# Feed-forward, first half: one joined power for LayerNorm and RMS norm, centring on ScalarE, half of the bias on VectorE

## The chip, the core and the metric

The kernel runs on one core of one Trainium2 chip. The metric is the device time of one execution in microseconds, as the median of several runs of the same program; beside the runs there is one profiled execution with its trace. The core has five engines that take their instructions in order, each from a queue of its own: PE (TensorE; PEld is its weight load), DVE (VectorE), ACT (ScalarE), POOL (GpSimd) and SP (DMA queues). They are kept together by semaphores alone.

## The reference

The program is a small decoder of two layers on x with 16 tiles of 128 rows by 256 columns, in float32. Its last part, the one that is changed, is a feed-forward block of two ternary-weight linear layers:

```python
def bitlinear158(x, w, b):
    xq = act_quant(rms_norm(x))        # rows scaled to integers of at most 127
    wq = weight_quant(w)               # weights -1, 0, 1 times one scale
    return jnp.einsum('bsd,od->bso', xq, wq) + b
...
h = silu(bitlinear158(x, w1, b1))      # 256 -> 1024
h = gelu(h)
h = layer_norm(h, ln_g, ln_b)
return bitlinear158(h, w2, b2)         # 1024 -> 256
...
x = x + _L1_ffn_ref(_layernorm(x), ...)
```

`_layernorm(x)` is (x - mean) / sqrt(var + eps) along the row, and `rms_norm` divides again by sqrt(mean of squares + eps), with eps 1e-5 in both.

## The kernel before

The work of the stage is written out as one program per engine. A helper, `pipeline`, calls a step function for t = 0, 1, 2, ... with the tile's buffer u = t mod 2 (a hardware loop in the middle, unrolled steps at both ends); a step touches several tiles at different depths. The feed-forward stage has a first half (`pe_first`, `act_first`, `dve_first`, `pool_first`), which ends with the 128x1024 tile H after the Silu, and a second half (`..._second`), which does Gelu, LayerNorm over 1024 columns, the second quantization and the second product. Names for the instructions of tile t in the first half, with their lines:

- DVE: bn_stats and bn_aggr (L208, L211), xn = (x - mean) * rstd (L228), the row's largest absolute value (L1531), `largest` (L1450), its reciprocal `inverse` (L1456), `q32`, the row times its factor plus a magic number that rounds (L1548), and `diag`, the identity times a row scale (L1551).
- POOL, all 128x1 but the last: var + eps (L216) and its power -0.5 (L219) for LayerNorm; mean square + eps (L1435), its power -0.5 (L1439) and that times 127 (L1442); `factor` (L1464), `inv_unscale` (L1467), `unscale` (L1473); and `x_bias`, which adds the last bias to the residual tile, 128x256 (L1564).
- ACT: the sum of squares of xn (L1485), a small copy that spaces out a wait (L1495), two Silu of 128x512 from PSUM with the row scale `unscale` (L1497), and the copy of the transposed integers as bf16 (`qT`, L1502).
- PE: two transposes of q32 (L1510), two bias products, diag times b1, each 128x512 in float32 (L1518), and four bf16 products 128x512 (L1523).

In step t PE does the transposes of tile t, then bias and products of tile t-1; DVE works on `largest`, `inverse` and `q32` of tile t, statistics of t+2, and xn and abs of t+1; ACT does squares of t+1, Silu of t-2 and qT of t; POOL does the factors of t, LayerNorm's root of t+2, the RMS root of t+1, then `unscale` and `x_bias` of t. The first tiles are prepared by `start` beside the end of the memory attention, which runs before; DVE's step 0 comes behind that stage's last write to x.

`unscale` of tile t waits until the Silu of tile t-2 has read the buffer, and `factor` of t+1 stands behind it on POOL:

```python
def pool_first(pool, t, u, i):
    if there(t):
        pool_factors(pool, t, u, 0)
    if there(t + 2):
        front_rstd(pool, f, t + 2, u)
    if there(t + 1):
        pool_rms(pool, t + 1, 1 - u, 0)
    if there(t):
        pool_unscale(pool, t, u, 0, (s["silu"], 2 * (t - 1)))
        ...                                        # x_bias of t
```

In the second half ACT does Gelu (L1573), the variance (L1577), the sum of squares (L1606) and two copies (L1581); DVE takes off the mean (L1629), scales by the root (`ln`, L1641), finds the largest (L1651), quantizes (L1656) and adds to x (L1635); POOL does the small columns (mean L1662 and L1665, root L1669 and L1672).

Of the kernel before, what the change touches and what calls it, by code (L numbers as in the profile page):

```python
# [8 lines left out]
P = 128  # L9
NB = 16  # L10
# [74 lines left out]
def build(nc, a, out, stages=6):  # L85

    ctx = ExitStack()
    with ctx:
# [33 lines left out]
        powers = sb("powers", 7)  # L122
# [1213 lines left out]
        def feed_forward(x_ready, before):  # L1336
# [12 lines left out]
                "var", "eps2", "rstd", "centred", "ln", "y_ps", "x_bias", "x_new")}  # L1349
# [21 lines left out]
                powers[:, k:k + 1] for k in range(7))  # L1371

# [58 lines left out]
            def pool_rms(pool, t, u, k):  # L1431
                n = NB * k + t
                pool.wait_ge(s["squares"], n + 1)
                wait(pool, s["rms"], n - 1)
                pool.tensor_tensor(ms_eps[u], ms[u], c_eps, ALU.add).then_inc(s["eps"], 1)  # L1435
# [6 lines left out]
                pool.tensor_tensor(rms127[u], rms[u], c_127, ALU.mult).then_inc(s["rms127"], 1)  # L1442
# [37 lines left out]
            def act_squares(act, t, u):  # L1480
                act.wait_ge(f.xn, f.base + t + 1)
                wait(act, s["eps"], t - 1)
                wait(act, s["squares"], t)

                act.activation(xn_all[:, 3072:3072 + D], slot2(xn, u, D), ACT.Square, scale=D ** -0.5,  # L1485
                               accum_out=ms[u]).then_inc(s["squares"], 1)

            def act_first(act, t, u, i):
                if there(t + 1):
                    act_squares(act, t + 1, 1 - u)  # L1490
                if there(t - 2):
                    act.wait_ge(s["h_ps"], 2 * (t - 1))
                    act.wait_ge(s["factor"], 3 * (t - 1))
                    wait(act, s["silu"], 2 * (t - 2))
                    act.copy(tick_act, c_eps)  # L1495
                    for j in range(2):
                        act.activation(H[:, ds((t - 2) * INNER + j * 512, 512)], HB[u][j],  # L1497
                                       ACT.Silu, scale=unscale[u]).then_inc(s["silu"], 1)
                if there(t):
                    act.wait_ge(s["qT_ps"], t + 1)  # L1500
                    wait(act, s["h_ps"], 2 * (t - 1))
                    act.activation(qT[u][:, 0:D], TB[u][:, 0:D], ACT.Identity, bias=c_nmagic  # L1502
                                   ).then_inc(s["qT"], 1)

            def pe_first(pe, t, u, i):
# [7 lines left out]
                if there(t - 1):  # L1513
# [423 lines left out]
```

## Time and profile before

| what | us |
|---|---|
| median of 3 runs | 770.20 |
| lowest and highest run | 769.21 and 771.85 |
| profiled execution, its own time | 765.48 |
| its span in the profile | 763.6 |

Over the span PE is busy 83%, DVE 71%, ACT 50% and POOL 43%. The first half of the feed-forward takes the span from about 605 to 665 us, the second half from there to 763.6. The rows further below are lines of the profile's timeline (start, duration, engine, line, operation, output<-inputs, shape, count, and in brackets how long the engine had been idle and what released it), of its windows (busy time of each engine in a stretch, and PEclk, the granted TensorE clock as a share of 2.4 GHz), and of its groups by form.

### The profile page before, as it was taken

How to read it: one execution, taken by the hardware profiler on the slowest of the kernel's cores; microseconds unless marked ns; L12 is line 12 of the kernel's file. 1: busy time of each engine (PE TensorE's matmuls, PEld its weight loads, DVE VectorE, ACT ScalarE, POOL GpSimd, SP SyncE). 2: the span in 40 equal slices, each digit the busy share in tenths (PEclk: the TensorE clock that was granted, in tenths of full speed). 3: DMA queues.
4: the chain of work that ended last, by engine and by line, in shares of the span. 5: the costliest groups of instructions: out<-in, count | busy, mean ns of one | idle time of the engine just before them, and what ended most of it. 6: DMA issues, size and time to landing. Idle time of an engine off the chain costs nothing. (4 is left out here: it accounts for less than half of the span.)

```text
span 763.6 us, 15646 instructions
## 1 busy us (share of the span) xinstructions
PE 634.6 (83%) x4418; PEld 453.0 (59%) x4419; DVE 544.2 (71%) x1180; ACT 385.6 (50%) x829; POOL 329.3 (43%) x642
## 2 busy tenths in 40 slices
PE   4999999969999799798998678999997489715665
PEld 3788888854444375476776567877786333314444
DVE  4789888856999865333223788999995556379995
ACT  2677777750000033143331456777775256679993
POOL 1223222254767333611113453333332478468883
PEclk9999999999999879989999889999998599956666
DMA  8904100001322000274531130000000000000011
GB/s 302 412 7 134 57 0 0 1 1 27 53 46 52 14 1 20 105 228 132 158 103 55 41 126 2 3 1 0 0 1 1 0 1 0 0 1 0 5 50 55
DMA packets 27337, 41.93 MB, mean 55 GB/s; under 512 B 3520, under 2 KB 22608, under 8 KB 26400
## 3 DMA queue, kind: packets, MB, share of 16 engines
q1 hardware_dynamic: 23808, 31.14, 13.4%
q0 software_dynamic: 3488, 10.28, 3.8%
q8 instruction: 22, 0.36, 0.2%
q14 instruction: 19, 0.16, 0.1%
HBM read 31.15 MB, written 10.26 MB: 54 GB/s over the span
## 5 line engine op out<-in xcount | busy, mean ns | idle before, releaser
L216 POOL TENSOR_TENSOR var_eps<-mv,powers 128x1 f32<-128x1 f32 x96 | 19.8, 206 | 229.5 <-DVE mv L211 229.2
L450 ACT COPY wide<-ps 128x512 f32<-128x512 f32 x128 | 75.2, 587 | 37.6 <-PE ps L307 37.2
L523 DVE TENSOR_REDUCE work<-ps 128x8 f32<-128x1024 f32 x64 | 78.0, 1219 | 15.0 <-PE ps L299 14.9
L676 PE MATMUL ps<-ctxT,small 128*128 128x512 f32 x192 | 83.7, 595 | 1.1 <-ACT xnT_all L652 0.8
L307 PE MATMUL ps<-ident,work 128*128 128x128 f32 x512 | 80.1, 279 | 3.5 <-ACT wide L450 3.5
L526 DVE TENSOR_TENSOR work<-ps,work 128x1024 f32<-128x1024 f32 x64 | 78.4, 1225 | 5.3 <-DVE work L523 0.2
L445 ACT ACTIVATE work<-work 128x1024 f32<-128x1024 f32 x64 | 67.8, 1059 | 15.1 <-DVE work L526 14.6
L715 POOL TENSOR_TENSOR ctxT<-xn_all 128x1024 f32 (+1 forms) x32 | 60.0, 1895 | 24.1 <-PE ps L676 24.1
L307 PEld LDWEIGHTS ps<-ident,work 128*128 128x128 f32 x512 | 59.0, 142 | 15.8 <-issue 11.3
L676 PEld LDWEIGHTS ps<-ctxT,small 128*128 128x128 f32 x192 | 36.2, 191 | 46.6 <-issue 43.3
L219 POOL TENSOR_TENSOR rstd<-var_eps,powers 128x1 f32<-128x1 f32 x96 | 55.3, 576 | 7.5
L1073 DVE TENSOR_TENSOR work<-work,ps 128x256 f32<-128x256 f32 x23 | 9.7, 421 | 59.0 <-ACT work L1067 59.0
L335 PE MATMUL ps<-xnT,w_qkv 128*128 128x128 f32 x256 | 38.9, 300 | 12.8 <-DVE work L526 11.3
L1083 POOL DMA_DIRECT2D sorted_y<-work x23 | 13.0, 565 | 77.3 <-DVE work L1078 77.3
L1039 PE MATMUL ps<-wide,work 128*128 x184 | 45.5, 392 | 0.0
L1621 PE MATMUL ps<-ident,work 128*128 128x128 f32 x128 | 27.3, 384 | 21.5 <-issue 17.3
L1614 PE MATMUL ps<-xnT_all,work 128*128 128x256 bf16 x128 | 23.5, 346 | 25.2 <-ACT work L1581 25.2
L208 DVE BATCH_NORM_STATS2 bn<-x 128x6 f32<-128x256 f32 (+1 forms) x96 | 40.4, 421 | 4.0 <-DMA x<-in_x 2.8
L335 PEld LDWEIGHTS ps<-xnT,w_qkv 128*128 128x128 f32 x256 | 34.3, 208 | 15.1 <-issue 13.3
L739 DVE TENSOR_TENSOR ctx_sb<-ps,xnT_all 128x1024 f32<-128x1024 f32 x32 | 38.9, 1216 | 4.9 <-DVEq L754 4.6
L747 DVE TENSOR_REDUCE wide<-ctx_sb 128x1024 f32 x32 | 39.0, 1220 | 4.5
L1154 ACT COPY tick_act<-powers 128x1 f32<-128x1 f32 x1 | 0.2, 191 | 81.2 <-DVE wide L747 81.2
(190 smaller groups left out, 1531.4 us busy)
## 6 DMA issues: line engine op xcount, KB each, us to landing
wide<-in_expert_gu SPq DMA_DIRECT2D x1, 4096.0 KB, 21.3
small<-hank SPq DMA_DIRECT2D x32, 128.0 KB, 3.7
sorted_x<-small POOLq DMA_DIRECT2D x1, 2944.0 KB, 11.9
work<-sorted_x SPq DMA_DIRECT2D x23, 128.0 KB, 2.1
sorted_y<-work POOLq DMA_DIRECT2D x23, 128.0 KB, 2.4
xn_all<-in_ctx_rev_t SPq DMA_DIRECT2D x1, 2048.0 KB, 10.9
wide<-in_expert_d SPq DMA_DIRECT2D x1, 2048.0 KB, 25.6
xn_all<-in_ffn_w SPq DMA_DIRECT2D x2, 1024.0 KB, 6.9
```

Source lines behind the costliest of these rows:

```text
L208: dve.bn_stats(slot2(f.bn_buf, u, 6), tile_of(x, t)).then_inc(f.bn_done, 1)
L219: pool.tensor_tensor(f.rstd_v[u], f.var_eps[u], powers[:, 0:1], ALU.pow).then_inc(f.rstd, 1)
L307: mm = pe.transpose(T[:, h * P:(h + 1) * P], prob[r][:, h * P:(h + 1) * P], ident)
L335: mm = pe.matmul(Q[:, j * P:(j + 1) * P], w[:, c, j * P:(j + 1) * P], xT(c), start=(c == 0), stop=(c == KT - 1), skip_group_check=True)
L445: act.activation(prob2[g], prob2[g], ACT.Exp, scale=ATT_SCALE).then_inc(s["exp"], 1)
L450: act.copy(probT[r], T).then_inc(s["pT"], 1)
L523: dve.tensor_reduce(m, S2[g], AX.X, ALU.max).then_inc(s["mx"], 1)
L526: dve.tensor_tensor(prob2[g].rearrange("p (h k) -> p h k", k=P), S2[g], m.unsqueeze(2).broadcast_to([P, 2 * GH, P]), ALU.subtract).then_in ...
L676: mm = pe.matmul(ps[4 * u + o], toep[u][:, c, lt * P:(lt + 1) * P], kv[u][:, c, half * 512:(half + 1) * 512], start=(c == 1 - lt), stop=(c ...
L715: pool.tensor_tensor(kv[u][:, c, :].rearrange("p (b i j) -> p b i j", i=CD, j=CD), chan.unsqueeze(3).broadcast_to([P, NB, CD, CD]), chan.u ...
L747: dve.tensor_reduce(dst[:, :, ds(h * CD, CD)], prod[lt].rearrange("p (b j i) -> p b j i", i=CD, j=CD), AX.X, ALU.add).then_inc(s["sum"], 1)
L1039: mm = pe.matmul(ps[2 * k + u][:, 0:NI], xsT[u][:, c * P:(c + 1) * P], w_ex_gu[:, c, ds(expert * (2 * NI) + k * NI, NI)], start=(c == 0), ...
```

## The change

- LayerNorm's power and RMS norm's are one: with v the row's variance, 1 / sqrt(v(1 + eps) + eps^2) is the product of both scales. POOL makes v times (1 + eps), plus eps squared, then the power; L216, L219 and ScalarE's pass for the squares (L1485) are gone, also for the first tiles.
- xn is now mean - x, made by ScalarE (`Identity`, scale -1, bias mean; 128x256), in place of L228 on DVE; the sign is put right by -127.
- Only the lower half of b1 is added by PE. The upper half goes through DVE: one scalar_tensor_tensor of 128x512, PSUM times `unscale` plus b1, to SBUF (`h_bias`), after which ScalarE does the upper Silu from SBUF.
- The order within a step is another: on DVE `largest`, `inverse`, statistics of t+2, `h_bias` of t-2, `q32` and `diag` of t, abs of t+1; on ACT lower Silu of t-2, qT of t, centring of t+2, upper Silu of t-2.
- `x_bias` is no longer done per tile: four adds of four tiles each (128x1024, the bias broadcast), two on POOL behind its last step of the first half and two behind the first root of the second half.
- ACT does the Gelu of tile 1 before the variance of tile 0.

```diff
             def pool_rms(pool, t, u, k):
+                if k == 0:
+                    pool.wait_ge(f.stats, f.base + t + 1)
+                    wait(pool, s["eps"], n - 1)
+                    pool.tensor_tensor(ms[u], f.var[u], c_1eps, ALU.mult).then_inc(s["squares"], 1)
...
             def act_first(act, t, u, i):
-                if there(t + 1):
-                    act_squares(act, t + 1, 1 - u)
                 if there(t - 2):
...
-                    for j in range(2):
-                        act.activation(H[:, ds((t - 2) * INNER + j * 512, 512)], HB[u][j],
-                                       ACT.Silu, scale=unscale[u]).then_inc(s["silu"], 1)
+                    act.activation(H[:, ds((t - 2) * INNER, 512)], HB[u][0],
+                                   ACT.Silu, scale=unscale[u]).then_inc(s["silu"], 1)
                 if there(t):
...
+                    if there(t + 2):
+                        act.wait_ge(f.stats, f.base + t + 3)
+                        act.wait_ge(s["rounded"], t + 1)
+                        act.wait_ge(s["abs"], t + 1)
                     act.activation(qT[u][:, 0:D], TB[u][:, 0:D], ACT.Identity, bias=c_nmagic
                                    ).then_inc(s["qT"], 1)
+                if there(t + 2):
+                    act.activation(slot2(xn, u, D), tile_of(x, t + 2), ACT.Identity, bias=f.mean[u],
+                                   scale=-1.0).then_inc(f.xn, 1)
+                if there(t - 2):
+                    upper = H[:, ds((t - 2) * INNER + 512, 512)]
+                    act.wait_ge(s["h_bias"], t - 1)
+                    act.activation(upper, upper, ACT.Silu).then_inc(s["silu"], 1)
...
-                    for j in range(2):
-                        pe.matmul(HB[1 - u][j], diag[1 - u], b1[:, j * 512:(j + 1) * 512],
-                                  start=True, stop=False)
+                    pe.matmul(HB[1 - u][0], diag[1 - u], b1[:, 0:512], start=True, stop=False)
...
             def dve_first(dve, t, u, i):
                 if there(t):
                     dve_largest(dve, t, u, 0)
+                    dve_inverse(dve, t, u, 0)
                 if there(t + 2):
-                    front_stats(dve, f, t + 2, u)
-                if there(t):
-                    dve_inverse(dve, t, u, 0)
-                if there(t + 1):
-                    front_xn(dve, f, t + 1, 1 - u, [(s["squares"], t), (s["rounded"], t), (s["abs"], t)])
-                    dve_abs(dve, t + 1, 1 - u)
+                    ffn_stats(dve, t + 2, u)
+                if there(t - 2):
+                    dve.wait_ge(s["h_ps"], 2 * (t - 1))
+                    dve.wait_ge(s["factor"], 3 * (t - 1))
+                    dve.scalar_tensor_tensor(H[:, ds((t - 2) * INNER + 512, 512)], HB[u][1], unscale[u],
+                                             b1[:, 512:1024], ALU.mult, ALU.add
+                                             ).then_inc(s["h_bias"], 1)
...
+                if there(t + 1):
+                    dve_abs(dve, t + 1, 1 - u)
...
             def pool_first(pool, t, u, i):
                 if there(t):
                     pool_factors(pool, t, u, 0)
-                if there(t + 2):
-                    front_rstd(pool, f, t + 2, u)
                 if there(t + 1):
                     pool_rms(pool, t + 1, 1 - u, 0)
                 if there(t):
                     pool_unscale(pool, t, u, 0, (s["silu"], 2 * (t - 1)))
-                    pool.wait_ge(f.xn, f.base + t + 1)
-                    pool.tensor_tensor(tile_of(x, t), tile_of(x, t), row_bias[:, 2 * D:3 * D],
-                                       ALU.add).then_inc(s["x_bias"], 1)
+
+            def pool_x_bias(pool, first):
+                tiles = x[:, first * D:(first + 4) * D].rearrange("p (t d) -> p t d", d=D)
+                bias2 = row_bias[:, 2 * D:3 * D].unsqueeze(1).broadcast_to([P, 4, D])
+                pool.tensor_tensor(tiles, tiles, bias2, ALU.add).then_inc(s["x_bias"], 4)
...
             def scalar(act):
...
                 act_gelu(act, 0, 0)
+                act_gelu(act, 1, 1)
                 act.wait_ge(s["mean"], 2)
                 act.wait_ge(s["squares"], NB)
                 act_var(act, 0, 0)
-                act_gelu(act, 1, 1)
+                act.wait_ge(s["var"], 1)
...
             def gpsimd(pool):
                 pipeline(pool, lambda t, u, i: pool_first(pool, t, u, i), 2, 0)
                 pool.wait_ge(f.xn, f.base + NB)
+                pool_x_bias(pool, 0)
+                pool_x_bias(pool, 4)
                 pool_mean(pool, 0, 0)
+                pool_mean(pool, 1, 1)
                 pool_rstd(pool, 0, 0)
-                pool_mean(pool, 1, 1)
+                pool_x_bias(pool, 8)
+                pool_x_bias(pool, 12)
```

## Rows read from the trace of the kernel before

**Rows 1.** Windows: length, busy us (count) of PE, PEld, DVE, ACT, POOL; PEclk, DMA, GB/s.

```profile
430.00:440.00 10.00, 6.54 (x54) 5.15 (x55) 9.67 (x17) 7.86 (x11) 4.29 (x6) 1.00 0.12 32
634.00:644.00 10.00, 8.78 (x31) 3.57 (x30) 6.60 (x27) 6.65 (x19) 8.81 (x28) 1.00 0.00 0
700.00:720.00 20.00, 12.37 (x64) 9.21 (x64) 19.47 (x33) 18.62 (x41) 16.03 (x34) 0.67 0.00 0
```

**Rows 2.** Groups by form over the whole span: operations that go.

```profile
L219 POOL TENSOR_TENSOR rstd<-var_eps,powers 128x1 f32<-128x1 f32 x96 | 55.3, 576 | 7.5
...
L1485 ACT ACTIVATE xn_all<-xn 128x256 f32<-128x256 f32 x16 | 6.7, 417 | 16.6 <-DVE xn L228 16.4
```

**Rows 3.** Timeline of PE and DVE in the steady first half, two steps.

```profile
638.69 1.03 PE L1523 MATMUL ps<-xnT_all,work 128*128 128x512 bf16 x4
...
639.76 0.28 DVE L1551 TENSOR_SCALAR work<-ident,ffn_cols 128x128 f32<-128x128 f32 x1 [0.18 <-PE ps L1523]
...
642.78 0.34 DVE L1548 TENSOR_SCALAR work<-xn,ffn_cols 128x256 f32<-128x256 f32 x1
...
643.04 0.28 DVE L1551 TENSOR_SCALAR work<-ident,ffn_cols 128x128 f32<-128x128 f32 x1
...
643.26 0.43 PE L1510 MATMUL ps<-ident,work 128*128 128x128 f32 x2 [0.61 <-DVE work L1548]
...
643.53 1.88 PE L1518 MATMUL ps<-xn_all,work 128*128 128x512 f32 x4
...
645.25 1.03 PE L1523 MATMUL ps<-xnT_all,work 128*128 128x512 bf16 x4
...
646.04 0.34 DVE L1548 TENSOR_SCALAR work<-xn,ffn_cols 128x256 f32<-128x256 f32 x1
...
646.44 0.44 PE L1510 MATMUL ps<-ident,work 128*128 128x128 f32 x2 [0.16 <-DVE work L1548]
```

**Rows 4.** Groups by form over the whole span: operations near the added ones, DVE and POOL.

```profile
L949 DVE TENSOR_TENSOR work<-work,ps 128x512 f32 x4 | 2.8, 689 | 10.0 <-PE ps L919 5.1 <-ACT work L942 4.9
...
L1635 DVE SCALAR_TENSOR_TENSOR x<-ps,ffn_cols,x 128x256 f32 x12 | 5.8, 479 | 0.0
L1564 POOL TENSOR_TENSOR x<-x,row_bias 128x256 f32 x10 | 7.2, 725 | 0.1
L715 POOL TENSOR_TENSOR ctxT<-xn_all 128x1024 f32 x28 | 52.4, 1892 | 24.1 <-PE ps L676 24.1
```

**Rows 5.** Timeline of DVE: `q32` of tile 3 and of tile 15.

```profile
619.28 0.35 DVE L1548 TENSOR_SCALAR work<-xn,ffn_cols 128x256 f32<-128x256 f32 x1 [2.19 <-POOL ffn_cols L1467]
...
658.68 0.35 DVE L1548 TENSOR_SCALAR work<-xn,ffn_cols 128x256 f32<-128x256 f32 x1 [1.54 <-POOL ffn_cols L1467]
```

**Rows 6.** Timeline of the first half's start: bias and products of tile 0, `unscale` of tile 2.

```profile
610.57 3.62 PE L1518 MATMUL ps<-xn_all,work 128*128 128x512 f32 x4
...
613.99 1.23 PE L1523 MATMUL ps<-xnT_all,work 128*128 128x512 bf16 x4
...
615.45 1.28 ACT L1497 ACT_TABLE_LOAD   x1
...
618.09 0.19 POOL L1473 TENSOR_TENSOR ffn_cols<-ffn_cols,small 128x1 f32<-128x1 f32 x1 [3.45 <-ACT wide L1497]
```

**Rows 7.** Timeline of the second half's first steps: Gelu 0, variance 0, root 0, `ln` 1.

```profile
667.53 1.06 ACT L1573 ACTIVATE wide<-wide 128x1024 f32<-128x1024 f32 x1
...
669.31 1.15 ACT L1577 ACTIVATE work<-wide,ffn_cols 128x1024 f32<-128x1024 f32 x1 [0.63 <-POOL ffn_cols L1665]
...
670.90 1.40 POOL L1672 TENSOR_TENSOR ffn_cols<-ffn_cols,powers 128x1 f32<-128x1 f32 x1
...
676.82 1.28 DVE L1641 SCALAR_TENSOR_TENSOR wide<-wide,ffn_cols,xn_all 128x1024 f32<-128x1024 f32 x1 [0.44 <-POOL ffn_cols L1672]
```

**Rows 8.** Timeline: an `x_bias` on POOL and an xn on DVE that meet.

```profile
651.36 0.72 POOL L1564 TENSOR_TENSOR x<-x,row_bias 128x256 f32 x1
...
651.71 0.52 DVE L228 TENSOR_SCALAR xn<-x,mv,rstd 128x256 f32 x1
```

More of the change, by code:

```diff
@@ L1348, in feed_forward @@
                 "factor", "rounded", "diag", "qT_ps", "qT", "h_ps", "silu", "gelu", "mean",
-                "var", "eps2", "rstd", "centred", "ln", "y_ps", "x_bias", "x_new")}
+                "var", "eps2", "rstd", "centred", "ln", "y_ps", "x_bias", "x_new", "h_bias")}
             w32 = [xn_all[:, 0:2048], xn_all[:, 2048:4096]]
@@ L1371, in feed_forward @@
                 powers[:, k:k + 1] for k in range(7))
+            c_1eps, c_eps2, c_n127 = (powers[:, k:k + 1] for k in range(7, 10))
             def sync(sp):
@@ L1432, in pool_rms @@
                 n = NB * k + t
+                if k == 0:
+                    pool.wait_ge(f.stats, f.base + t + 1)
+                    wait(pool, s["eps"], n - 1)
+                    pool.tensor_tensor(ms[u], f.var[u], c_1eps, ALU.mult).then_inc(s["squares"], 1)
                 pool.wait_ge(s["squares"], n + 1)
                 wait(pool, s["rms"], n - 1)
-                pool.tensor_tensor(ms_eps[u], ms[u], c_eps, ALU.add).then_inc(s["eps"], 1)
+                pool.tensor_tensor(ms_eps[u], ms[u], c_eps2 if k == 0 else c_eps, ALU.add
+                                   ).then_inc(s["eps"], 1)
                 pool.wait_ge(s["eps"], n + 1)
@@ L1441, in pool_rms @@
                 wait(pool, s["factor"], made(k, t - 1))
[L1442 removed]
+                pool.tensor_tensor(rms127[u], rms[u], c_n127 if k == 0 else c_127, ALU.mult
+                                   ).then_inc(s["rms127"], 1)
             def dve_largest(dve, t, u, k):
@@ L1478, in feed_forward, with ffn_stats, act_apart @@
             HB = [[ps[1], ps[2]], [ps[3], ps[4]]]
[L1480 to L1486, printed above, removed]
+            def ffn_stats(dve, t, u):
+                wait(dve, f.xn, f.base + t - 1)
+                wait(dve, s["squares"], t - 1)
+                front_stats(dve, f, t, u)
+            def act_apart(act, t, u):
+                act.wait_ge(f.stats, f.base + t + 1)
+                wait(act, s["rounded"], t - 1)
+                wait(act, s["abs"], t - 1)
+                act.activation(slot2(xn, u, D), tile_of(x, t), ACT.Identity, bias=f.mean[u], scale=-1.0
+                               ).then_inc(f.xn, 1)
             def act_first(act, t, u, i):
-                if there(t + 1):
-                    act_squares(act, t + 1, 1 - u)
                 if there(t - 2):
@@ L1523, in pe_first @@
                             mm = pe.matmul(HB[1 - u][j], qT[1 - u][:, c * P:(c + 1) * P],
-                                           wq[0][:, c, j * 512:(j + 1) * 512], start=False,
-                                           stop=(c == KT - 1))
+                                           wq[0][:, c, j * 512:(j + 1) * 512],
+                                           start=(j == 1 and c == 0), stop=(c == KT - 1))
                         mm.then_inc(s["h_ps"], 1)
@@ L1917, in layouts @@
         "of_head": np.stack([(np.arange(P) // HD) % 2 == e for e in range(2)], 1).astype(np.float32),
-        "powers": np.tile(np.float32([-0.5, EPS, 127, MAGIC, -MAGIC, 1 / INNER, -INNER ** -0.5]), (P, 1)),
+        "powers": np.tile(np.float32([-0.5, EPS, 127, MAGIC, -MAGIC, 1 / INNER, -INNER ** -0.5,
+                                      1 + EPS, EPS * EPS, -127]), (P, 1)),
         "slot_iota": np.tile(np.concatenate([np.arange(NS), NE - np.arange(NE),
```

15 lines of the change are left out of this document (6 added, 9 removed).

## The prediction

> **What bounds the kernel now.** I read the windows first, then the timeline of the first half step by step, then its start and its end. The even stretch of the first half takes (658.68 - 619.28) / 12 = 3.28 us a tile [rows 5]. There POOL is busy 8.81 of 10 us and PE 8.78 [rows 1]; DVE and ACT have a third of their time free. So POOL's list of small operations and PE's products bind together. PE's step has 1.72 us of float32 bias, 643.53 to 645.25 [rows 3], as much as transposes and bf16 products together. The first tiles are slower: PE starts at 1.2 GHz, the four bias products take 3.62 us instead of 1.88 [rows 3, 6], ScalarE loads the Silu table behind the first product, and `q32` of tile 3 waits on POOL behind `unscale`, which waited 3.45 us for the first Silu [rows 5, 6]. In the second half DVE is busy 19.47 of 20 us [rows 1]: what the first half gains or loses reaches the end as the shift of DVE's work there, so I follow the change to `ln` of tile 1 at 676.82 [rows 7] and take that shift for the whole.
>
> **The even stretch.** POOL loses LayerNorm's root and its eps (0.58 and about 0.2), ACT the squares (0.42) [rows 2], POOL also `x_bias` (0.73) [rows 4]; PE loses half the bias, 0.86. Counted engine by engine, every one would fit in 2.6 us a tile. But the new order makes a ring. `h_bias` of t-2 stands ahead of `q32` of t on DVE, and waits for all products of t-2; PE does these behind the transposes of t-1, which wait for `q32` of t-1. Round the ring, from rows 3: `q32` to transposes 0.44 (0.48 in one step, 0.40 in the next); to the bias 0.27; half bias 0.86; products 1.03; their end to DVE's start 0.04 (639.72 to 639.76); `h_bias`; back at `q32`. `h_bias` was never run. Below, 0.69 for a two-input operation of that shape from PSUM; above, 0.96, twice the 0.48 of the same operation on half the shape [rows 4]. 256 columns more at the 1.04 ns that lie between 0.48 and the 1.28 of `ln` [rows 4, 7] give 0.75. DVE's neighbours overlap by 0.08 (0.34 long, next start after 0.26) [rows 3]: 0.67. The ring is 3.31 us, bounds 3.25 and 3.52. Against 3.28 it is **+0.3 us** over 12 steps (-0.4 to +2.9). Centring on ACT (0.42 as the pass that goes, same shape [rows 2]), abs and the statistics lie inside the ring's waits: DVE's work a step is 6.60 / 3.05 steps = 2.16 [rows 1], less an xn, plus 0.75, some 2.5. If that cover went, DVE's 2.5 would be the next bound, still below the ring.
>
> **The start.** Between `q32` of tile 0 and of tile 1 the squares and the root of tile 2 ahead of the RMS root fall away, and xn: 0.58 + 0.2 + 0.42 and its accumulator's read, about 1.6 together (bounds 0.6 and 2.0). The bias of tile 0 is halved at the slow clock, (613.99 - 610.57) / 2 = 1.7 less [rows 6]. The products of tile 0 start at 610.7 and take 1.9 at 1.2 GHz, to 612.6 instead of 615.2. So the table load ends at 614.1, not 616.7. From there to `unscale` two Silu took 1.36; now qT and centring, 0.45 each, stand between them: `unscale` at 616.35. To `q32` of tile 3 it was another 1.19 with 0.73 of `x_bias` in it; now 0.46: 616.8 instead of 619.28, **-2.5 us**.
>
> **The end of the half.** Behind the last transposes PE has two tiles' bias and products and nothing else: two halves of bias less, **-1.7 us**. The upper Silu comes behind `h_bias`, which is done while the lower one runs; I take 0.1 for it. The first Gelu moves from 667.53 to 663.7, a lead of 3.8.
>
> **The wide adds.** 16 adds of 0.73 become four of 128x1024. Bounds: 1.89 for a POOL operation of that shape, 2.90 for four times 0.725 [rows 4]. I take 2.32: 0.19, a 128x1 operation [rows 6], plus four times the rest of 0.725. The Trainium skill's GPSIMD Engine Reference, section on elementwise cycle accounting, gives 4497 ns for a two-input add of 2048 columns, an estimate of 2.25 here; by that the sum below would be -0.6. The first two lie beside the last Silu, the table load and the first Gelu, some 6 us, and cost nothing; if they ran over, the mean of tile 0 would be late. The other two stand on POOL between the root of tile 0 and that of tile 1, and that is on the path. Where an add and a DVE operation met before, DVE's was done only 0.15 us behind the add's end (652.23 and 652.08), and took 0.52, against 0.34 for another of its shape [rows 3, 8]: DVE was held. The Trainium skill's page SBUF — State Buffer, section SBUF: two separate sides, calls the pair of ports that VectorE and GpSimd share an exclusive lock, held for the whole instruction. The row agrees, and by that rule this change pays for its wide adds; were it not so, rival 1 would hold.
>
> Worked out: Gelu of 0 and 1 (1.06 each [rows 7]) from 663.7 to 665.8, the mean of tile 0 beside the second. Variance at 665.8; the root comes 2.99 later as before (669.31 to 672.30), 668.8. First wide add to 671.1, holding `ln` of tile 0, which then needs 1.1, to 672.2; second add behind it to 674.5, holding the mean's subtraction of tile 1 to 675.6; root of tile 1 about 0.75 (0.19 and 0.58 [rows 2, 6]), and `ln` of tile 1 at 676.35 instead of 676.82: **-0.5 us** in all. With adds of 1.89 it is -1.3, with 2.90 +0.7.
>
> **The sum.** -2.5 + 0.3 - 1.7 + 0.1 = -3.8 at the Gelu, of which 3.3 are given back by the two adds. Against the profiled execution's own 765.48 that is 765.0; that execution lies 4.7 below the median, and I put the difference on the median: 769.7 us. I call under 0.3% (2.3 us) no change, about what a measurement of this kernel can tell.
>
> **Rivals.**
> 1. The adds don't hold DVE. Then `ln` of 0 and the subtraction of 1 run beside them, and only POOL's order counts: both adds end at 668.8 + 4.64 = 673.4, root at 674.2, a lead of 2.6; with 1.89 each, 3.5. About 767.2. For it: it needs nothing but cheaper adds; against it: rows 8. 0.22.
> 2. The ring doesn't bind, because products of t-2 end earlier than the order says. Then DVE's 2.5 us set the step: 12 x 0.78 = 9.4 less, 760.3. Against it: PE takes instructions in order, and each wait is in the code. 0.06.
> 3. TensorE's clock falls, slower. PE works 2.16 of 3.31 us, not 3.03 of 3.28, and idles 1.1 in each step. A step at 1.2 GHz costs 0.85 more for the bias, 0.87 for the products, 0.2 for the transposes: 1.95. In the second half, where PE does short groups between waits, the granted clock is 0.67 on average; against it, another stretch had PE busy 6.54 of 10 at 1.00 [rows 1]. It decides from two slow steps beyond the start: -0.5 + 3.9 = +3.4, 773.6; half of the steps slow would give +11. The Trainium skill's TensorE: Matmul & The Clock Gate, section HAM oscillation, tells of loops whose waits throttle the clock again in every round; by it this rival would hold, and rows 1 show both cases. 0.22.
> 4. No change as forecast, through the give-back: 0.47; the last 0.03 are spread over both ends.
>
> **Numbers.** Faster by over 0.3%: rivals 1 and 2 and part of the rest, 0.30. Within: 0.47. Slower: 0.23. The range takes in the cheap adds without holding on one side and three slow steps on the other (-0.5 + 5.9): 765.2 to 775.0; beyond it lie rival 2 and a clock that goes on falling. The likeliest case's own range is 768.0 to 772.4.
>
> **What would show it.** In the changed profile: `q32` of tile 3 near 616.8 by the span's clock; 3.3 us between `q32` of successive tiles, with DVE released into `h_bias` by PE's products and PE into the transposes by `q32`; `h_bias` near 0.75; the first Gelu near 663.7; four wide adds near 2.3, the third with an `ln` beside it that lasts over 3 us; `ln` of tile 1 near 676.3. I am wrong on the ring if a step takes under 3.1 us, on the adds if `ln` of tile 0 keeps 1.28, on the start if the slow clock lasts beyond tile 1.

## The result and the profile after

The changed kernel takes 772.64 us (median of 20 runs, 769.34 to 775.30), the kernel before 770.20 (20 runs beside them, 766.23 to 775.75). The ratio is 1.0029, 95% interval 1.0015 to 1.0043: slower by 1.2 to 3.3 us. The forecast was 769.7, 0.5 us faster.

The profiled execution took 775.04 us of its own, span 772.6. Of the 9.0 us between the two spans 6.1 lie ahead of `largest` of tile 0, nearly all of that stretch in stages that the change does not touch. It starts at 605.06 before (610.22 in a second profile of the kernel before, so the first was an early one) and here at

```profile
611.18 0.20 DVE L1459 TENSOR_SCALAR ffn_cols<-ffn_cols 128x1 f32<-128x1 f32 x1
```

So every time below that is called "relative" is counted from this instruction of its own profile. The lines have moved: bias L1539, products L1543, transposes L1532, half bias (`h_bias`) L1564, `q32` L1571, `unscale` L1482, Gelu L1598, mean taken off L1654, `ln` L1666, root of the second half L1697, wide adds L1590.

Windows of the even stretch and of the second half (columns as in [rows 1]):

```profile
640.00:650.00 10.00, 6.12 (x24) 2.42 (x23) 7.40 (x28) 6.19 (x15) 5.07 (x21) 1.00 0.00 0
706.00:726.00 20.00, 12.70 (x64) 9.46 (x63) 19.46 (x33) 18.79 (x41) 16.84 (x37) 0.67 0.00 0
```

POOL fell from 8.81 to 5.07 us in 10 and PE from 8.78 to 6.12: the work did go, yet no engine is busy even 75% of the time. The timeline of DVE: `q32` of tiles 3 and 15 [rows 5].

```profile
624.22 0.34 DVE L1571 TENSOR_SCALAR work<-xn,ffn_cols 128x256 f32<-128x256 f32 x1
...
665.17 0.34 DVE L1571 TENSOR_SCALAR work<-xn,ffn_cols 128x256 f32<-128x256 f32 x1
```

(665.17 - 624.22) / 12 = 3.41 us a tile, where it was 3.28. One step of PE, DVE and POOL shows why [rows 3]:

```profile
637.96 0.34 DVE L1571 TENSOR_SCALAR work<-xn,ffn_cols 128x256 f32<-128x256 f32 x1
...
638.36 0.44 PE L1532 MATMUL ps<-ident,work 128*128 128x128 f32 x2 [1.23 <-DVE work L1571]
...
638.63 1.02 PE L1539 MATMUL ps<-xn_all,work 128*128 128x512 f32 x2
...
639.49 1.03 PE L1543 MATMUL ps<-xnT_all,work 128*128 128x512 bf16 x4
...
640.46 0.19 POOL L1482 TENSOR_TENSOR ffn_cols<-ffn_cols,small 128x1 f32<-128x1 f32 x1 [1.40 <-ACT wide L1525]
640.70 0.75 DVE L1564 SCALAR_TENSOR_TENSOR wide<-ps,ffn_cols,xn_all 128x512 f32 x1 [0.39 <-POOL ffn_cols L1482]
...
641.37 0.34 DVE L1571 TENSOR_SCALAR work<-xn,ffn_cols 128x256 f32<-128x256 f32 x1
```

This is the ring: 0.40 + 0.27 + 0.86 + 1.03, then 0.18 from the products' end (640.52) to `h_bias` (640.70), then 0.67. PE waits 1.2 to 1.3 us for DVE in each step. The one part that is longer than forecast is the 0.18 (0.16 in every second step of the loop).

The start, on PE, with `unscale` of tile 2 on POOL and `h_bias` of tile 1 on DVE [rows 6]:

```profile
614.89 1.92 PE L1539 MATMUL ps<-xn_all,work 128*128 128x512 f32 x2
617.03 1.49 PE L1543 MATMUL ps<-xnT_all,work 128*128 128x512 bf16 x3 [0.22 <-issue]
619.62 0.69 PE L1532 MATMUL ps<-ident,work 128*128 128x128 f32 x2 [1.10 <-DVE work L1571]
620.10 1.92 PE L1539 MATMUL ps<-xn_all,work 128*128 128x512 f32 x2
621.81 1.70 PE L1543 MATMUL ps<-xnT_all,work 128*128 128x512 bf16 x4
...
622.09 0.19 POOL L1482 TENSOR_TENSOR ffn_cols<-ffn_cols,small 128x1 f32<-128x1 f32 x1 [4.80 <-ACT wide L1525]
...
623.55 0.75 DVE L1564 SCALAR_TENSOR_TENSOR wide<-ps,ffn_cols,xn_all 128x512 f32<-128x512 f32 x1 [2.36 <-PE ps L1543]
```

Tile 0's bias takes 1.92 instead of 3.62, as planned; but PE now pauses 1.10 us behind its products, and bias and products of tile 1 still run at the slow clock (1.92 and 1.70; 1.02 and 1.03 in the next step).

The second half's first steps [rows 7], from all engines but PE:

```profile
672.22 1.06 ACT L1598 ACTIVATE wide<-wide 128x1024 f32<-128x1024 f32 x1
...
675.89 1.40 POOL L1697 TENSOR_TENSOR ffn_cols<-ffn_cols,powers 128x1 f32<-128x1 f32 x1
...
677.26 5.63 POOL L1590 TENSOR_TENSOR x<-x,row_bias 128x1024 f32<-128x1024 f32 x2
677.32 3.36 DVE L1666 SCALAR_TENSOR_TENSOR wide<-wide,ffn_cols,xn_all 128x1024 f32<-128x1024 f32 x1 [0.44 <-POOL ffn_cols L1697]
...
681.86 2.12 DVE L1654 SCALAR_TENSOR_TENSOR wide<-wide,ffn_cols,xn_all 128x1024 f32<-128x1024 f32 x1
...
684.10 0.55 POOL L1697 TENSOR_TENSOR ffn_cols<-ffn_cols,powers 128x1 f32<-128x1 f32 x1
...
684.69 1.28 DVE L1666 SCALAR_TENSOR_TENSOR wide<-wide,ffn_cols,xn_all 128x1024 f32<-128x1024 f32 x1 [0.71 <-POOL ffn_cols L1697]
```

Two wide adds run in 677.26 to 682.89, the first to 679.60; the two DVE passes that meet them take 3.36 and 2.12 us instead of 1.28, and end 1.08 and 1.09 us behind the add that they met. The second add in turn takes 3.33 instead of 2.34, as it begins while the first pass still runs. The account, relative, before against after:

| | before | after | shift | forecast |
|---|---|---|---|---|
| `q32` of tile 3 | 14.22 | 13.04 | -1.2 | -2.5 |
| from there to `q32` of tile 15 | 39.40 | 40.95 | +1.6 | +0.3 |
| from there to the end of the last products | 6.15 | 4.29 | -1.9 | -1.7 |
| from there to the first Gelu | 2.70 | 2.76 | +0.1 | +0.1 |
| from there to `ln` of tile 1 | 9.29 | 12.47 | +3.2 | +3.3 |
| `ln` of tile 1 | 71.76 | 73.51 | +1.75 | -0.5 |

Three rows came as forecast; the first two are 2.6 us worse together.

At the last `ln` (tile 15) the shift is +1.6. Behind it the program still runs for 13.4 to 16.8 us, and the length of this stretch goes with the granted clock there. Its windows in the longest and in the shortest case, both from experiments below (`q32` first, adds per tile; columns as in [rows 1]):

```profile
750.75:767.50 16.75, 9.54 (x41) 6.43 (x40) 5.89 (x13) 4.92 (x9) 3.15 (x9) 0.50 0.19 63
```

```profile
756.20:769.50 13.30, 5.86 (x44) 4.22 (x42) 5.87 (x13) 4.92 (x9) 2.83 (x9) 0.88 0.23 79
```

In three profiles of the kernel before, or of its experiment, the stretch is 14.2, 13.4 and 13.4 us, in the four of the changed kernel 15.5, 15.5, 14.2 and 15.9. So a whole time can differ by 2 us or more from what the last `ln` shows; whether the change lengthens this stretch or its clock falls by chance is not shown.

### The profile page after: what moved, and what is told of

Read it like the earlier page. It is cut to its first block and busy times, and to the rows that moved or that the text cites. A ratio compares the mean times of both kernels' runs of the same rounds, so it can differ in the third digit from the quotient of the medians.

```text
span 772.6 us, 15552 instructions
## 1 busy us (share of the span) xinstructions
PE 626.2 (81%) x4385; PEld 449.4 (58%) x4387; DVE 552.5 (72%) x1180; ACT 386.1 (50%) x813; POOL 319.4 (41%) x614
## 5 line engine op out<-in xcount | busy, mean ns | idle before, releaser
L216 POOL TENSOR_TENSOR var_eps<-mv,powers 128x1 f32<-128x1 f32 x80 | 16.8, 210 | 227.6 <-DVE mv L211 226.8
L523 DVE TENSOR_REDUCE work<-ps 128x8 f32<-128x1024 f32 x64 | 78.0, 1219 | 16.0 <-PE ps L299 15.9
L307 PE MATMUL ps<-ident,work 128*128 128x128 f32 x512 | 80.6, 281 | 3.9 <-ACT wide L450 3.9
L307 PEld LDWEIGHTS ps<-ident,work 128*128 128x128 f32 x512 | 59.6, 143 | 16.2 <-issue 12.5
L1646 PE MATMUL ps<-ident,work 128*128 128x128 f32 x128 | 29.2, 405 | 26.0 <-issue 20.5
L219 POOL TENSOR_TENSOR rstd<-var_eps,powers 128x1 f32<-128x1 f32 x80 | 44.7, 559 | 6.2
L1646 PEld LDWEIGHTS ps<-ident,work 128*128 128x128 f32 x128 | 24.4, 213 | 29.4 <-issue 26.8
```

Source lines behind the costliest of these rows:

```text
L219: pool.tensor_tensor(f.rstd_v[u], f.var_eps[u], powers[:, 0:1], ALU.pow).then_inc(f.rstd, 1)
L307: mm = pe.transpose(T[:, h * P:(h + 1) * P], prob[r][:, h * P:(h + 1) * P], ident)
L523: dve.tensor_reduce(m, S2[g], AX.X, ALU.max).then_inc(s["mx"], 1)
L1646: mm = pe.transpose(TB2[1 - u][c // 4][:, c % 4 * P:(c % 4 + 1) * P], q32[1 - u][:, c * P:(c + 1) * P], ident)
```

## The experiments

Every ratio refers to the runs of the kernel before on the same chip; "Gain" is against the changed kernel, by the ratios (770 times the difference from 1.0029). "Step" is the mean from `q32` of tile 4 to that of tile 15, "last `ln`" that of tile 15, both relative.

| kernel | us | ratio (95%) | gain | `q32` 3 | step | last `ln` |
|---|---|---|---|---|---|---|
| before | 770.20 | 1 | | 14.22 | 3.26 | 144.32 |
| changed | 772.64 | 1.0029 (1.0015 to 1.0043) | | 13.04 | 3.41 | 145.90 |
| no wide adds | 767.20 | 0.9955 (0.9928 to 0.9982) | 5.7 | 13.25 | 3.41 | 140.83 |
| adds per tile | 769.19 | 0.9971 (0.9944 to 0.9997) | 4.5 | 13.69 | 3.42 | 141.23 |
| `q32` first | 769.53 | 0.9986 (0.9957 to 1.0015) | 3.3 | 10.89 | 3.13 | 140.15 |
| bias on TensorE | 766.07 | 0.9938 (0.9916 to 0.9959) | 7.0 | 10.96 | 2.94 | 139.29 |
| no factor wait | 772.98 | 1.0017 (0.9993 to 1.0041) | 0.9 | 13.25 | 3.41 | 145.84 |
| fixed address | 771.04 | 1.0008 (0.9977 to 1.0039) | 1.6 | 10.81 | 3.33 | 142.32 |
| DVE unrolled | 771.56 | 0.9997 (0.9964 to 1.0030) | 2.5 | 13.18 | 3.34 | 144.95 |
| TensorE busy | 770.61 | 1.0001 (0.9978 to 1.0025) | 2.2 | 9.48 | 3.42 | 142.28 |
| before, TensorE busy | 770.14 | 1.0000 (0.9976 to 1.0024) | | 14.15 | 3.26 | 144.32 |
| three edits | 760.20 | 0.9876 (0.9840 to 0.9913) | 11.8 | 10.69 | 2.87 | 132.00 |
| three edits, busy | 756.28 | 0.9803 (0.9769 to 0.9837) | 17.4 | 8.76 | 2.87 | 130.40 |

**1. No wide adds.** The last bias is left out with them.

```diff
-                    dve.wait_ge(s["x_bias"], t - 2)
...
-                pool_x_bias(pool, 0)
-                pool_x_bias(pool, 4)
...
-                pool_x_bias(pool, 8)
-                pool_x_bias(pool, 12)
```

> The changed kernel without its four wide additions of the last bias on POOL and without the wait on them in the second half (leaves out the addition of the last bias, and nothing else). Forecast's theory: the adds hold DVE's shared accesses, so the first layer norm's two passes take 1.1 to 1.3 us each instead of 3.36 and 2.12, and `ln` of tile 1, counted from `largest` of tile 0, comes 2.5 to 3.3 us earlier than in the changed kernel (at about 70.5 instead of 73.5); the time falls by about 3 us, to 769.5. Rival 1 (the adds cost nothing, some other wait sets the first layer norms): `ln` of tile 1 stays at 73.5 and the time stays at 772.6.

`ln` of tile 0, the mean taken off tile 1 and `ln` of tile 1 (DVE's timeline of this kernel, where L1665 is `ln`):

```profile
675.82 1.29 DVE L1665 SCALAR_TENSOR_TENSOR wide<-wide,ffn_cols,xn_all 128x1024 f32<-128x1024 f32 x1 [0.44 <-POOL ffn_cols L1696]
...
678.28 1.28 DVE L1654 SCALAR_TENSOR_TENSOR wide<-wide,ffn_cols,xn_all 128x1024 f32<-128x1024 f32 x1
...
679.66 1.29 DVE L1665 SCALAR_TENSOR_TENSOR wide<-wide,ffn_cols,xn_all 128x1024 f32<-128x1024 f32 x1
```

Without the adds the two passes take 1.29 and 1.28 and `ln` of tile 1 comes at 70.18, 3.3 us earlier: the give-back is the adds' own, and rival 1 falls. The last `ln` gains 5.1, 1.7 more than expected: from `ln` of tile 1 to that of tile 2 it is 4.80 here and 6.50 in the changed kernel (also 6.50 before), because the mean of tile 2 stands behind the adds on POOL and ScalarE's variance of tile 2 waits for it.

**2. The adds per tile.** Each tile's own 128x256 add, on POOL between the next tile's root and `unscale`, in place of the four wide ones.

```diff
                 if there(t):
+                    pool.wait_ge(f.xn, f.base + t + 1)
+                    pool.tensor_tensor(tile_of(x, t), tile_of(x, t), row_bias[:, 2 * D:3 * D],
+                                       ALU.add).then_inc(s["x_bias"], 1)
                     pool_unscale(pool, t, u, 0, (s["silu"], 2 * (t - 1)))
```

> The changed kernel with the last bias added per tile (128x256) on POOL inside the first half, between the root of the next tile and `unscale`, instead of by four wide adds at its end; nothing is left out. Forecast's theory: the adds fit into POOL's idle 1.2 to 1.4 us of a step and cost the ring nothing there, and the first layer norms are free, so the time falls by 2.5 to 3.3 us, to about 769.7. Rival: each add (some 0.6 to 0.7 us) holds DVE's passes of that step or makes `unscale` late, so the step grows by 0.2 to 0.6 us and 2.4 to 7 us are lost again: 772 to 777.

The step stays at 3.42 with 16 adds of 0.73 us in POOL's wait, and the last `ln` comes 4.7 us earlier. The forecast's theory holds, with the same 1.7 us on top; the rival falls.

**3. `q32` ahead of the half bias.**

```diff
+                if there(t):
+                    dve.wait_ge(s["factor"], 3 * t + 2)
+                    wait(dve, s["qT_ps"], t - 1)
+                    dve.tensor_scalar(q32[u][:, 0:D], slot2(xn, u, D), factor[u], MAGIC, ALU.mult,
+                                      ALU.add).then_inc(s["rounded"], 1)
                 if there(t - 2):
...
                 if there(t):
-                    dve.wait_ge(s["factor"], 3 * t + 2)
-                    wait(dve, s["qT_ps"], t - 1)
-                    dve.tensor_scalar(q32[u][:, 0:D], slot2(xn, u, D), factor[u], MAGIC, ALU.mult,
-                                      ALU.add).then_inc(s["rounded"], 1)
                     wait(dve, s["h_ps"], 2 * (t - 1))
```

> The changed kernel with the quantising pass (q32) of a tile ahead of the half bias of the tile two before on DVE; nothing is left out. Ring theory (q32 behind the half bias closes the loop q32, transposes, bias, products, half bias, q32): without that order the loop is open, the step falls from 3.41 us to what the next chain allows, 2.95 to 3.1 us (the chain upper Silu, unscale, factor, or TensorE's own 2.9 us of work), over 12 steps 4 to 5.5 us less, so about 767.5. Rival (an engine's own work or the clock sets the step, not the order): 3.4 us a step, time within 1 us of the changed kernel.

The timeline of DVE and POOL in this kernel (L1570 is `h_bias`, L1564 `q32`):

```profile
639.93 0.19 POOL L1482 TENSOR_TENSOR ffn_cols<-ffn_cols,small 128x1 f32<-128x1 f32 x1 [1.20 <-ACT wide L1525]
...
640.44 0.35 DVE L1564 TENSOR_SCALAR work<-xn,ffn_cols 128x256 f32<-128x256 f32 x1 [0.23 <-POOL ffn_cols L1476]
...
640.73 0.75 DVE L1570 SCALAR_TENSOR_TENSOR wide<-ps,ffn_cols,xn_all 128x512 f32 x1
```

Only the order on one engine changed, and the step fell from 3.41 to 3.13: the ring did bind, and rival 2 falls. What binds next is the chain upper Silu, `unscale`, `factor`, `q32` (the releasers in the lines), a little above the 2.95 to 3.1 that I expected; experiment 7, which opens this chain as well, comes to 2.87. The start gains 2.2 us too. The trace gains 5.7 us by the first Gelu, the time 3.3 with an interval of 2.2 either way; 1.3 us of the difference lie behind the last `ln` (16.75 us in this profile, 15.50 in the changed kernel's). The expected 767.5 was too low.

**4. The half bias undone.** TensorE adds both halves again and both Silus read PSUM; the joined norm, the centring on ScalarE and the wide adds stay.

```diff
-                    pe.matmul(HB[1 - u][0], diag[1 - u], b1[:, 0:512], start=True, stop=False)
+                    for j in range(2):
+                        pe.matmul(HB[1 - u][j], diag[1 - u], b1[:, j * 512:(j + 1) * 512],
+                                  start=True, stop=False)
...
-                    act.activation(H[:, ds((t - 2) * INNER, 512)], HB[u][0],
-                                   ACT.Silu, scale=unscale[u]).then_inc(s["silu"], 1)
+                    for j in range(2):
+                        act.activation(H[:, ds((t - 2) * INNER + j * 512, 512)], HB[u][j],
+                                       ACT.Silu, scale=unscale[u]).then_inc(s["silu"], 1)
...
-                    act.activation(upper, upper, ACT.Silu).then_inc(s["silu"], 1)
...
-                    dve.scalar_tensor_tensor(H[:, ds((t - 2) * INNER + 512, 512)], HB[u][1], unscale[u],
-                                             b1[:, 512:1024], ALU.mult, ALU.add
-                                             ).then_inc(s["h_bias"], 1)
```

> The changed kernel with its half bias undone: TensorE adds both halves of the first bias again, both Silus read PSUM, DVE's half bias is gone; the joined norm, the subtraction on ScalarE and the wide adds stay; nothing is left out. Theory (the loop over the half bias, and not the joined norm, is what holds the changed kernel's step): without it TensorE's own work binds, about 0.27 + 1.72 + 0.86 us and handovers, a step of 2.95 to 3.1 us in place of 3.41, 3.5 to 5 us off by tile 15, of which the later end of the half (upper bias and both Silus behind the last products) gives back up to 1.5: time 2 to 4.5 us under the changed kernel. Rival (the joined norm's chain, POOL's root, `factor` and `q32`, binds all the same): step 3.3 or more, time within 1 us of the changed kernel.

A window of its even stretch (columns as in [rows 1]), and one step of PE's timeline (L1529 transposes, L1537 bias, L1542 products):

```profile
638.00:648.00 10.00, 9.87 (x35) 4.67 (x36) 6.56 (x27) 7.30 (x18) 5.58 (x23) 1.00 0.00 0
```

```profile
640.82 0.38 PE L1529 MATMUL ps<-ident,work 128*128 128x128 f32 x2
641.04 1.88 PE L1537 MATMUL ps<-xn_all,work 128*128 128x512 f32 x4
642.76 1.03 PE L1542 MATMUL ps<-xnT_all,work 128*128 128x512 bf16 x4
```

PE does 0.86 us more a tile and the step is 0.47 us shorter, with PE at 9.87 of 10. The end of the half is 2.05 us longer (6.34 against 4.29), as the bias is back. In all 6.6 us of the trace and 7.0 of the time, more than I expected, since the start came 2.1 us earlier as well; TensorE's clock was up early in this profile, so that part may be the clock's and not the edit's (experiment 6). So the change holds two parts of opposite sign: with its half bias left out it is 0.6% faster than the kernel before, and the half bias on DVE, with the start that came with it, loses 0.9%.

**5. What makes 0.18 out of 0.04.** Three edits at the same place: the second wait of `h_bias` dropped in the loop; `h_bias` written to a fixed buffer; DVE's loop written out.

```diff
                     dve.wait_ge(s["h_ps"], 2 * (t - 1))
-                    dve.wait_ge(s["factor"], 3 * (t - 1))
+                    if isinstance(t, int):
+                        dve.wait_ge(s["factor"], 3 * (t - 1))
```

> The changed kernel in which, inside the hardware loop, DVE's half bias waits for the products alone and no longer for `unscale` as well (which the previous step's order has long made). Theory A (the second wait of the instruction, with a value from a register, is what makes the handover from the products to the half bias 0.15 to 0.18 us instead of 0.04): the step falls from 3.41 to about 3.30 us, the time by 1.2 to 1.4 us. Theory B (POOL's `unscale` of the same tile ends last and lets the half bias go): the half bias starts a few hundredths earlier at most, the step falls by 0.04 or less. Theory C (the handover is the queue's own, with one wait or two): step 3.41 as before, time unchanged.

```diff
-                    dve.scalar_tensor_tensor(H[:, ds((t - 2) * INNER + 512, 512)], HB[u][1], unscale[u],
+                    dve.scalar_tensor_tensor(q32[u][:, 512:1024], HB[u][1], unscale[u],
...
-                    act.activation(upper, upper, ACT.Silu).then_inc(s["silu"], 1)
+                    act.activation(upper, q32[u][:, 512:1024], ACT.Silu).then_inc(s["silu"], 1)
```

> The changed kernel in which DVE writes the half bias into a fixed buffer (one of two, by the tile's parity) instead of into the tile's own place in H, and the upper Silu reads it from there; nothing is left out. In the loop the place in H is reckoned from a register, in the unrolled steps it is a constant. Theory A (the reckoning of the address stands between the end of the wait and the half bias, and makes the handover 0.15 to 0.18 us in the loop against 0.04 in the unrolled steps): handover 0.03 to 0.06, step 3.41 to about 3.29 us, time down by 1.3 us. Theory B (the wait on a register's value, or the loop itself, costs it): handover and step as they were.

```diff
-                pipeline(dve, lambda t, u, i: dve_first(dve, t, u, i), 2, 2)
+                for t in range(NB + 2):
+                    dve_first(dve, t, t % 2, t // 2)
```

> The changed kernel with DVE's part of the first half written out step by step instead of as a hardware loop; the other engines keep their loops; nothing is left out. Theories A and B alike (what costs 0.15 to 0.18 us at the half bias comes with the loop: an address or a wait value from a register): handover 0.03 to 0.04, step about 3.27 to 3.30 us, time down by 1.2 to 1.5 us. Theory C (the handover is set by PE or POOL, which keep their loops): step 3.41 as it was.

Products and `h_bias` in the timelines, first with one wait, then with the fixed address:

```profile
643.95 1.03 PE L1543 MATMUL ps<-xnT_all,work 128*128 128x512 bf16 x4
...
645.16 0.75 DVE L1565 SCALAR_TENSOR_TENSOR wide<-ps,ffn_cols,xn_all 128x512 f32 x1 [0.39 <-PE ps L1543]
```

```profile
639.67 1.03 PE L1543 MATMUL ps<-xnT_all,work 128*128 128x512 bf16 x4
...
640.74 0.75 DVE L1564 SCALAR_TENSOR_TENSOR work<-ps,ffn_cols,xn_all 128x512 f32<-128x512 f32 x1 [0.44 <-PE ps L1543]
```

And in the changed kernel itself, in one of the unrolled steps at the end, where the place in H is a constant:

```profile
663.44 1.03 PE L1543 MATMUL ps<-xnT_all,work 128*128 128x512 bf16 x4
...
664.50 0.75 DVE L1564 SCALAR_TENSOR_TENSOR wide<-ps,ffn_cols,xn_all 128x512 f32<-128x512 f32 x1 [1.21 <-PE ps L1543]
```

With one wait the handover is 645.16 - 644.98 = 0.18 as before: neither the second wait nor POOL's `unscale` is the cause, though the changed kernel's profile names `unscale` as the releaser. With a fixed address, and the loop and its register waits kept, it is 640.74 - 640.70 = 0.04, and the step 3.33; written out, with H as the target, the handover is 0.04 and the step 3.34. The changed kernel's own unrolled steps have 0.03 to 0.04 as well. So the place in H, reckoned from the loop's register, costs 0.12 to 0.14 us in each turn of the ring inside the loop. Without the cost 1.0 us is won from tile 3 to tile 15 (39.96 against 40.95), somewhat less than these ten turns add up to, as `q32` then starts 0.72 behind `h_bias` in four of the steps, and not 0.67. The whole times are too close for intervals of 0.3% to show as little.

**6. The clock at the start.** Seven matmuls into an unread bank, in PE's waits of the first steps; then the same in the kernel before (three and four, ahead of tiles 0 and 1).

```diff
             def pe_first(pe, t, u, i):
+                if isinstance(t, int) and t < 3:
+                    for k in range(3 if t == 0 else 2):
+                        pe.matmul(ps[5], wq[0][:, 0, 0:P], wq[0][:, 0, 0:512], start=True, stop=True)
```

> The changed kernel with seven extra 128x512 matmuls into a bank of PSUM that nothing reads, in TensorE's waits of the first three steps of the first half (three before the transposes of tile 0, two each before those of tiles 1 and 2); nothing is left out. Theory (TensorE's pauses around `q32` of tiles 1 and 2 kept the granted clock at 1.2 GHz for the bias and products of tile 1): these take 1.02 and 1.03 us instead of 1.92 and 1.70, `q32` of tile 3 comes 1.3 to 1.6 us earlier, time down by as much. Rival (the clock's rise does not hang on those pauses, or the extra matmuls delay the transposes): `q32` of tile 3 within 0.3 us of 13.0 after `largest` of tile 0, or later, and the time unchanged.

> The kernel before the change with seven extra matmuls of the same kind in TensorE's waits ahead of the transposes of tiles 0 and 1; nothing is left out. Theory (the clock costs the old start as well: its four bias matmuls of tile 0 took 3.62 us against 1.88 for those of tile 1): bias of tile 0 about 1.9 us, products 1.03, `q32` of tile 3 at 12.2 to 12.6 after `largest` of tile 0 instead of 14.2, time 1.6 to 2 us lower (0.9975 to 0.998 of before). Rival (POOL's chain to `unscale` holds the old start): 14.2 and unchanged.

Bias and products of tile 0 on PE, in the changed kernel with the extra work and in the kernel before with it (L1508 is the extra work):

```profile
609.63 1.02 PE L1542 MATMUL ps<-xn_all,work 128*128 128x512 f32 x2
610.49 1.03 PE L1546 MATMUL ps<-xnT_all,work 128*128 128x512 bf16 x4
```

```profile
611.50 1.91 PE L1508 MATMUL ps<-xnT_all 128*128 128x512 bf16 x4
...
614.64 3.62 PE L1521 MATMUL ps<-xn_all,work 128*128 128x512 f32 x4
```

In the changed kernel tile 0 already runs at the full clock, and `q32` of tile 3 comes 3.6 us earlier, more than I expected; the time gains 2.2 us, with an interval that just reaches nothing. In the kernel before the clock did not rise for work of the same kind, so that run says nothing on what a faster clock is worth there.

Three more profiles of the changed kernel and one of the kernel before, each with a single time:

> The changed kernel as it is, another profile. If the late rise of TensorE's clock in its first half is its own: bias and products of tile 1 at about 1.9 and 1.7 to 1.9 us, `q32` of tile 3 at 13.0 to 13.3 after `largest` of tile 0. If it was chance: 1.02 and 1.03 us, `q32` of tile 3 at 10.5 to 11.5.

> As for the run before it: the late rise as a property of the changed kernel gives `q32` of tile 3 at 13.0 to 13.3, chance gives either value from run to run.

> As for the two runs before it: 13.0 to 13.3 for `q32` of tile 3 if the late rise is the changed kernel's own, 10.5 to 11.5 in some of the three if it is chance.

> The kernel before the change as it is, another profile. If its start holds from run to run: bias of tile 0 about 3.6 us, `q32` of tile 3 at 14.1 to 14.3 after `largest` of tile 0. If its clock too rises at another place: bias of tile 0 under 3 us, `q32` of tile 3 at 12.2 to 13.5.

`q32` of tile 3 came at 13.15, 10.82 and 13.25, with times of 773.96, 770.55 and 773.47. The timeline of PE in the second of them, with `h_bias` of tile 1 and `q32` of tile 3 on DVE:

```profile
614.03 1.91 PE L1539 MATMUL ps<-xn_all,work 128*128 128x512 f32 x2
616.16 0.89 PE L1543 MATMUL ps<-xnT_all,work 128*128 128x512 bf16 x3 [0.22 <-issue]
618.16 0.44 PE L1532 MATMUL ps<-ident,work 128*128 128x128 f32 x2 [1.11 <-DVE work L1571]
618.44 1.02 PE L1539 MATMUL ps<-xn_all,work 128*128 128x512 f32 x2
...
619.30 1.03 PE L1543 MATMUL ps<-xnT_all,work 128*128 128x512 bf16 x4
...
620.37 0.75 DVE L1564 SCALAR_TENSOR_TENSOR wide<-ps,ffn_cols,xn_all 128x512 f32<-128x512 f32 x1 [0.64 <-PE ps L1543]
...
621.13 0.35 DVE L1571 TENSOR_SCALAR work<-xn,ffn_cols 128x256 f32<-128x256 f32 x1
```

The granted clock during bias and products of tile 1 says the same (windows, columns as in [rows 1]), in the first profile of the changed kernel and then in this one:

```profile
619.60:623.50 3.90, 3.88 (x8) 1.43 (x8) 1.41 (x7) 2.40 (x5) 1.26 (x6) 0.54 0.00 0
```

```profile
618.16:620.30 2.14, 2.14 (x8) 0.86 (x8) 1.40 (x7) 2.13 (x5) 0.00 (x0) 1.00 0.00 0
```

0.50 of 2.4 GHz is the lower level, 1.00 the upper; the 0.54 is a stretch that ends at the upper one. The same program has two starts, 2.2 to 2.4 us apart: the clock rises within tile 0's products, or only at the end of tile 1's. Of seven profiles whose first steps are the same (the four of the changed kernel, no wide adds, no factor wait, DVE unrolled) one rose early; with the fixed address, whose first steps do the same work, it did too. In a late start and in the early one TensorE pauses as long ahead of the transposes of tile 2 (1.10 and 1.11 us), so that pause does not decide between them; what does is open. The kernel before gave 13.49 in its second profile, with its bias at 3.06.

**7. A version that beats both.** Edits 2 and 3 together, and `unscale` waiting for what still reads it instead of the upper Silu; then the seven matmuls of edit 6 as well.

```diff
-                    pool_unscale(pool, t, u, 0, (s["silu"], 2 * (t - 1)))
+                    wait(pool, s["h_bias"], t - 1)
+                    pool_unscale(pool, t, u, 0, (s["silu"], 2 * t - 3))
```

> The changed kernel with three edits together: `q32` ahead of the half bias, the last bias added per tile on POOL, and `unscale` waiting for the lower Silu and the half bias of the tile two before instead of for its upper Silu as well; nothing is left out. With the gains of the single runs (5.7 us by the end of the first half, 4.7 us from the adds) and the loop over upper Silu, unscale, factor and q32 opened too: step 3.13 to about 2.95 us (TensorE's own work), 2 us more; together 10 to 12.5 us under the changed kernel, 760 to 763 us. If POOL, with 0.65 us more work a step, becomes the bound: step 3.1 to 3.4 and 764 to 768 us.

> The kernel of the three edits (`q32` first, adds per tile, `unscale` without the upper Silu) with the seven extra matmuls in TensorE's first waits as well; nothing is left out. Theory (the clock at the start costs there too): `q32` of tile 3 at 8.5 to 9.5 after `largest` of tile 0 instead of 10.7, time 1 to 2 us lower, 758.5 to 759.5. Rival (that start is held by `unscale` and `factor`, not by TensorE): unchanged at 760.2 within the interval.

The first gives 760.20 as expected, step 2.87, with DVE now the busiest engine in the even stretch:

```profile
640.00:650.00 10.00, 7.43 (x28) 2.87 (x27) 8.62 (x31) 7.26 (x17) 7.96 (x27) 1.00 0.00 0
```

The second gives 756.28, 1.97% under the kernel before: `q32` of tile 3 at 8.76 as expected, and the last `ln` 1.6 us earlier. The time moved by more than that (0.73%, 5.6 us, on another chip). Another 1.6 us lie behind the last `ln` (14.26 against 15.82); the rest is not explained.

## Why the prediction was wrong

**Right: the structure.** The ring, the end of the half (-1.9 for -1.7), the last Silu (+0.1), and the give-back (3.2 for 3.3) came as worked out. `h_bias` took 0.75, the undisturbed pair of adds 2.35 and 2.34 for 2.32, and `ln` of tile 0 over 3 us. The Trainium skill says in SBUF — State Buffer, section SBUF: two separate sides, that whichever of a VectorE pass that needs the shared ports and a GpSimd instruction starts first has them for the whole instruction, and that the other is blocked. 3.36 and 2.12 against 1.28 bear it out, as does the 3.33 of the second add, and experiment 1 shows that the adds are the cause.

**Wrong: "their end to DVE's start 0.04".** I took that term from `diag` in [rows 3], an instruction with a fixed address. In the loop `h_bias` has a place from the loop's register, and its handover is 0.16 to 0.18. That is 1.0 of the 1.3 us by which the even stretch missed; with the fixed address the step is 3.33 for a forecast of 3.31.

**Wrong: the start, "-2.5".** I followed the table load, Silu, `unscale` and `factor` to `q32` of tile 3. `unscale` of tile 2 came even earlier than reckoned (10.91 relative, for 616.35 - 605.06 = 11.29). But on DVE `q32` of tile 3 stands behind `h_bias` of tile 1, which waited until 12.37 for the products of tile 1: the ring that I had found for the even stretch closes at the first tiles already, and I left it out there. With it I left out the clock of the work that now lies on the path: bias and products of tile 1 took 3.41 us at the lower level (620.10 to 623.51). In the repeat whose clock rose early they took 1.89 (618.44 to 620.33), and through the same ring `q32` of tile 3 came at 10.82, ahead of the 616.8 - 605.06 = 11.74 that I had reckoned. So the ring alone does not make the start late; the late clock on it does, in most of the profiles. What makes the clock rise late is not shown. The sign that I had named, a slow clock beyond tile 1, was set too far: it lasted through tile 1 and no longer. With `q32` first, or without the half bias, `q32` of tile 3 came at 10.89 and 10.96; in both the clock was up early too, so order and clock are not parted there.

Both errors together are 2.6 us, the other rows of the account came 0.3 better: -0.5 becomes +1.75 in the trace, where the runs measured +2.2 (1.2 to 3.3). A forecast come true would have been luck: in the repeat with the early clock `ln` of tile 1 stands at 71.32, 0.44 before the 71.76 of the kernel before, because a start that is 3.4 earlier covers the 1.6 that the even stretch loses.

**The rivals.** 1 fell with experiment 1, 2 with experiment 3. Rival 3 had nearly the right price and the wrong place: a slow step was to cost 1.95 (its three parts add up to 1.92), and bias and products of tile 1 cost 1.52 more and the transposes ahead of them 0.2. But TensorE's granted clock stays at 1.00 in the even stretch though PE idles 1.2 to 1.3 us a step, and one slow step at the start, in most profiles, is what there was of it. The Trainium skill's TensorE: Matmul & The Clock Gate, section HAM oscillation, tells of a loop whose DMA waits throttle the clock in every round. I took it to speak for this rival, but the waits that it gives are longer than these, and this loop, by its 1.00, does not do so.

## What to carry to other kernels

Taking work off the two busiest engines gained nothing: the new order tied TensorE and VectorE into a ring longer than either engine's work, and the wide adds gave back 3.2 us. When an instruction is put in front of another on an in-order queue, walk the circle of waits that it closes, at the first tiles as well as in the even stretch, and at the clock that TensorE has there. An instruction on that circle should have a fixed address, or its reckoning must be counted. And four small adds hidden in an engine's waits beat one wide add that sits on the path and holds a neighbour.

## What was not expected of the hardware

- An address from a loop register costs 0.12 to 0.14 us between the end of a wait and the instruction (0.16 to 0.18 against 0.04 on DVE), and the profile books that time as a wait for another engine.
- The same program starts with TensorE's clock rising in either of two places, 2.2 to 2.4 us apart by `q32` of tile 3. That the number of slow matmuls varies from run to run is also what the Trainium skill says in TensorE: Matmul & The Clock Gate, section Part 1: The HAM clock gate (the "warmup" mystery).
- With extra matmuls in TensorE's waits the clock was up at tile 0's bias in two kernels, one profile each, which none of the twelve profiles of the changed kernel and its variants without them shows; in a third kernel, the one before the change, it was not. Why not there stays open.
